# GpSimd, VectorE and TensorE share the work anew in a two-part attention kernel, and the front is put in another order

### What does this kernel compute?

```python
xn = _layernorm(x, axis=-1)                      # x: (8, 512, 128)
s = _L0_attn_ref(xn, Wq, bq, Wdown, bdown, Wup, bup, Wout, bout)
g = _silu(_L0_ffn_ref(xn, ...))
x = x + s * g
...
# _L0_attn_ref: 16 heads of 8; q, k, v projected, q and k rotated
att = jnp.einsum('bthd,btgd->bthg', q, k) / jnp.sqrt(jnp.float32(Dh))
att = jax.nn.softmax(att, axis=-1)
out = jnp.einsum('bthg,btgd->bthd', att, v)
return out.reshape(B, T, D) @ Wout + bout
...
# _L0_ffn_ref: 4 key/value groups of 4 query heads, over the axis of 8
scores = jnp.where(causal, jnp.einsum('bgqsd,bgtd->bgqst', qb, kb) * scale, min)
ao = jnp.einsum('bgqst,bgtd->bgqsd', jax.nn.softmax(scores, axis=-1), vb)
h1 = hidden_states + ao @ proj_weight.T
ln2 = _layer_norm(h1, ln2_weight, ln2_bias)
# router, top 2 of 8 experts, capacity, two matmuls with gelu, scatter back
return h1 + moe_out
```

### Which lines change?

The lists of TensorE and ScalarE in the front put all four tiles' projections ahead of the first attention block. The exponentials have three buffers in turn where they had two, and the value products of odd tiles go to a second place. GpSimd makes the value products of units 2 to 5 (before: 4 to 6) and the second score halves of batches 3 to 7 (before: 4 to 6), that of batch 3 ahead of its expert loop. TensorE sums both score halves of batch 2. The experts wait for the differences of batch 2 where they waited for those of batch 1. In the diff, lines that only replace a buffer index `par` by `u % 3` are left out.

```diff
-TURNS = [(kind, int(h), g) for kind, h in ("z0", "z1", "z2", "x0", "z3", "b0", "x1", "b1", "x2", "x3", "b2", "b3") for g in range(2)]
+TURNS = [(kind, int(h), g) for kind, h in ("z0", "z1", "z2", "z3", "x0", "b0", "x1", "b1", "x2", "x3", "b2", "b3") for g in range(2)]
 PIECES = [("qkv", h, j) for h in range(TT) for j in reversed(range(S // 2))] 
...
-POOL_UNITS = (4, 5, 6)
-PLACED = (0, 1, 3)
+POOL_UNITS = (2, 3, 4, 5)
+PLACED = (0, 3)
...
-TURNED_SCORES = ((0, 0), (0, 1), (1, 0), (1, 1))
+TURNED_SCORES = ((0, 0), (0, 1), (1, 0), (1, 1), (2, 0), (2, 1))
-POOL_SCORES = {4: 0, 5: 1, 6: 3}
+POOL_SCORES = {3: -1, 4: 0, 5: 2, 6: 4, 7: 6}
...
-COPY_AFTER = {0: 5, 2: 6}
+COPY_AFTER = {0: 5, 2: 6, 4: 7}
...
-        def value_to(par, t):
-            at = 4 * UNIT + (t * S - t * (t - 1) // 2) * D
-            return room(prod, at, (S - t) * QH, G, HD)[:, :, 2 * par:2 * par + 2, :].rearrange("p m l d -> p l m d")
-        def values_from(s, t):
-            at = 4 * UNIT + (t * S - t * (t - 1) // 2 + s - t) * D
-            return prod[:, at:at + D]
+        def values_at(h, t):
+            at = (t * S - t * (t - 1) // 2) * D
+            if h % 2 == 0:
+                return prod, 4 * UNIT + at
+            return (qkv_h[:, 0].rearrange("p s c -> p (s c)"), at - S * D) if t else (flat, 5120)
+        def value_to(h, par, t):
+            return room(*values_at(h, t), (S - t) * QH, G, HD)[:, :, 2 * par:2 * par + 2, :].rearrange("p m l d -> p l m d")
+        def values_from(h, s, t):
+            of, at = values_at(h, t)
+            return of[:, at + (s - t) * D:at + (s - t + 1) * D]
         grid = 2 * S * S * QH
         sc = score[:].rearrange("p l m -> p (l m)")[:, 0:grid].rearrange("p (l m t) -> p l m t", l=2, t=S)
-        sc2 = [score[:].rearrange("p l m -> p (l m)")[:, (1 + i) * grid:(2 + i) * grid].rearrange("p (l m t) -> p l m t", l=2, t=S) for i in range(2)]
+        sc2 = [score[:].rearrange("p l m -> p (l m)")[:, (1 + i) * grid:(2 + i) * grid].rearrange("p (l m t) -> p l m t", l=2, t=S) for i in range(3)]
         ssum = [hsum[:, i, :].rearrange("p (l m) -> p l m", l=2) for i in range(2)]
...
         def piece_bank(k):
-            return (PIECE_BANK, PIECE_BANK_2)[k % 2] if k < S else PIECE_BANK
+            return (PIECE_BANK, PIECE_BANK_2)[k % 2]
         def bank_free(k):
...
                 dve.wait_ge(W["s_max"], u + 1)
-                units_made(dve, max(u - 1, 0))
-                V.tensor_tensor(sc2[par], sc, smax.unsqueeze(3).broadcast_to([P, 2, S * QH, S]), ALU.subtract).then_inc(W["s_diff"], 1)
+                units_made(dve, max(u - 2, 0))
+                V.tensor_tensor(sc2[u % 3], sc, smax.unsqueeze(3).broadcast_to([P, 2, S * QH, S]), ALU.subtract).then_inc(W["s_diff"], 1)
             def values_of_unit(u):
                 h, par = u // 2, u % 2
...
                 if u in POOL_UNITS:
                     return
                 dve.wait_ge(W["s_norm"], u + 1)
-                if h:
-                    dve.wait_ge(W["turned"], turn_of("b", h - 1, 1)[0])
+                if h >= 2:
+                    dve.wait_ge(W["turned"], turn_of("b", h - 2, 1)[0])
                 dve.wait_ge(W["v_placed"], PLACED.index(h) + 1)
...
                 turned_before(s, p)
+                if (s, p) in TURNED_SCORES and p:
+                    wait_past(dve, "pv_summed", 2 * (s - 1))
                 for i in range(2):
...
             turn_twice_normed(1)
-            project_rows(1, (3, 2, 1, 0))
+            project_rows(1, (3, 2))
             turn_twice_normed(2)
+            project_rows(1, (1, 0))
             project_rows(2, (3, 2))
+            turn_twice_normed(3)
+            project_rows(2, (1, 0))
+            project_rows(3, (3, 2, 1, 0))
             pe.wait_ge(W["consts_in"], n_consts)
             M.matmul(bank[5][0:LAT, 0:D], C["wdown"][:], less0, start=True, stop=True)
             M.transpose(bank[5][:, D:2 * D], C["wproj"][:], C["identf"][:]).then_inc(W["lat_ready"], 1)
-            pe.wait_ge(W["piece_kept"], S)
+            pe.wait_ge(W["piece_kept"], len(PIECES))
             M.matmul(bank[6][:, 0:D], less0, C["wq"][:], start=True, stop=False)
...
                         for t in range(s + 1):
-                            i = M.matmul(dst[:, s % TT * P:(s % TT + 1) * P], values_from(s, t), C["identf"][:], is_transpose=True, start=(t == 0), stop=(t == s))
+                            i = M.matmul(dst[:, s % TT * P:(s % TT + 1) * P], values_from(h, s, t), C["identf"][:], is_transpose=True, start=(t == 0), stop=(t == s))
                     i.then_inc(W["turned"], 1)
             def project_block(h):
...
-            project_rows(2, (1, 0))
             turn_normed(0)
-            turn_twice_normed(3)
             turn_block(0)
-            project_rows(3, (3, 2))
             project_block(0)
-            project_rows(3, (1, 0))
             turn_normed(1)
             turn_block(1)
+            project_block(1)
             turn_normed(2)
-            project_block(1)
             turn_normed(3)
             def expert(e):
...
             pe.wait_ge(W["k_kept"], 1)
+            project_q(0)
             turn_block(3)
-            project_q(0)
             project_block(3)
...
             project_q(3)
+            turn_scores(4)
+            turn_scores_back(4)
+            turn_scores(5)
             attention_out(0)
+            turn_scores_back(5)
             project_v(2)
             project_q(4)
             turn_sums(1)
             sum_values(1, 0)
             sum_values(1, 1)
-            pe.wait_ge(W["row_diff"], 2)
+            pe.wait_ge(W["row_diff"], 3)
             pe.wait_ge(W["index_done"], 2)
...
             twice_normed(1)
+            twice_normed(2)
             keep_z(1)
             exponentials_of_unit(0)
-            keep_qkv(1, (3, 2))
-            twice_normed(2)
-            keep_qkv(1, (1, 0))
+            keep_qkv(1, (3, 2, 1, 0))
             keep_z(2)
             exponentials_of_unit(1)
             keep_qkv(2, (3, 2))
+            twice_normed(3)
+            keep_qkv(2, (1, 0))
+            exponentials_of_unit(2)
+            keep_z(3)
+            keep_qkv(3, (3, 2, 1, 0))
...
-            exponentials_of_unit(2)
-            keep_qkv(2, (1, 0))
-            place_values(1)
-            twice_normed(3)
+            exponentials_of_unit(3)
             keep_normed(0)
-            keep_z(3)
-            exponentials_of_unit(3)
             keep_block(0)
             normed(1)
-            keep_qkv(3, (3, 2))
+            keep_normed(1)
+            place_values(3)
             exponentials_of_unit(4)
-            keep_qkv(3, (1, 0))
-            keep_normed(1)
+            normed(2)
             exponentials_of_unit(5)
             keep_block(1)
-            normed(2)
             keep_normed(2)
-            exponentials_of_unit(6)
-            place_values(3)
             normed(3)
             keep_normed(3)
+            exponentials_of_unit(6)
             second_roots(*FIRST_TILES, 1)
...
             exponentials(1)
+            copy_q(3)
+            keep_scores(4)
+            keep_scores(5)
+            keep_attention(0)
             copy_q(4)
             widen_share(1)
-            keep_attention(0)
             keep_share(1)
...
             def value_products(u):
                 pool.wait_ge(W["s_norm"], u + 1)
-                pool.wait_ge(W["turned"], turn_of("b", h - 1, 1)[0])
+                if h >= 2:
+                    pool.wait_ge(W["turned"], turn_of("b", h - 2, 1)[0])
...
+            for s in [i for i, after in POOL_SCORES.items() if after < 0]:
+                score_products(s)
             pool.wait_ge(W["zero_rows"], 16 * S)
```

More of the change, by code:

```diff
@@ L502, in values_of_unit @@
                 dve.wait_ge(W["s_exp"], u + 1)
-                V.tensor_reduce(ssum[par], sc2[par], AX_X, ALU.add).then_inc(W["s_sum"], 1)
+                V.tensor_reduce(ssum[par], sc2[u % 3], AX_X, ALU.add).then_inc(W["s_sum"], 1)
                 dve.wait_ge(W["s_sum"], u + 1)
@@ L506, in values_of_unit @@
                 dve.wait_ge(W["s_rsum"], u + 1)
-                V.tensor_tensor(sc2[par], sc2[par], srcp[par].unsqueeze(3).broadcast_to([P, 2, S * QH, S]), ALU.mult).then_inc(W["s_norm"], 1)
+                V.tensor_tensor(sc2[u % 3], sc2[u % 3], srcp[par].unsqueeze(3).broadcast_to([P, 2, S * QH, S]), ALU.mult).then_inc(W["s_norm"], 1)
                 if u in POOL_UNITS:
@@ L515, in values_of_unit @@
                 for t in range(S):
-                    i = V.tensor_tensor(value_to(par, t),
-                                        sc2[par][:, :, t * QH:, t].unsqueeze(3).broadcast_to([P, 2, (S - t) * QH, HD]),
+                    i = V.tensor_tensor(value_to(h, par, t),
+                                        sc2[u % 3][:, :, t * QH:, t].unsqueeze(3).broadcast_to([P, 2, (S - t) * QH, HD]),
                                         v[:, t, 2 * par:2 * par + 2].unsqueeze(2).broadcast_to([P, 2, (S - t) * QH, HD]), ALU.mult)
```

(9 more changed lines are left out.)

### Where does the old version spend its time?

How to read it: one execution, slowest core, us unless ns; L and a number is a source line. 1 busy time by engine, 2 the same in 40 slices (tenths; PEclk the granted TensorE clock), 3 DMA queues, 4 the chain that set the end, 5 groups by cost and what they waited for, 6 DMA issues and landing times.

```text
span 410.1 us, 5444 instructions
## 1 busy us (share of the span) xinstructions
PE 296.7 (72%) x1851; PEld 252.3 (62%) x1851; DVE 355.8 (87%) x523; ACT 187.6 (46%) x411; POOL 254.6 (62%) x280
## 2 busy tenths in 40 slices
PE   0767377641727874969079789999999989989890
PEld 0755267541727763969058568787969659668740
DVE  4979959959796989759999999999899999996666
ACT  2666463257551335441013527556572666551050
POOL 2199853583187776777437270387798777775351
PEclk9959576885686995687769969999999999999996
DMA  7399980000001111111290312121422321111936
GB/s 198 74 241 220 282 244 2 2 0 0 0 20 54 53 54 46 53 55 53 80 297 1 104 55 70 47 88 50 139 79 66 112 71 53 45 54 46 326 111 179
DMA packets 53722, 38.15 MB, mean 93 GB/s; under 512 B 5497, under 2 KB 50366, under 8 KB 53694
## 3 DMA queue, kind: packets, MB, share of 16 engines
q1 hardware_dynamic: 49086, 28.25, 26.8%
q0 software_dynamic: 4608, 9.54, 6.9%
HBM read 16.55 MB, written 21.23 MB: 92 GB/s over the span
## 4 chain that ended last, share of the span: by engine, by line
DVE 48%; PE 17%; POOL 12%; issue 12%; ACT 5%; SPq 4%; DMA 1%; DVEq 0%; POOLq 0%; ACTq 0%
DVE prod L321 12%; DVE prod L313 9%; DVE score L690 9%; POOL prod L1449 7%; PE banks L888 5%; PE banks L1003 3%; PE banks L907 3%; POOL prod L1457 2%; POOL expert_rows L1531 2%; DVE score L675 2%; DVE prod L516 2%; PE banks L1046 2%; DVE prod L310 2%; SPq L341 2%; DVE stat L425 2%
## 5 line engine op out<-in xcount | busy, mean ns | idle before, releaser
L1531 POOL DMA_INDIRECT expert_rows<-flat,to_at x80 | 79.2, 989 | 34.8 <-issue 21.2
L321 DVE TENSOR_TENSOR prod<-score,banks 128x2048 f32<-128x2048 f32 x32 | 71.0, 2268 | 10.6 <-PE banks L1003 7.1
L1046 PE MATMUL banks<-c_identf,prod 128*128 128x128 f32 x512 | 60.2, 281 | 5.1 <-DVE prod L321 5.1
L1046 PEld LDWEIGHTS banks<-c_identf,prod 128*128 128x128 f32 x512 | 58.6, 146 | 6.1 <-DVE prod L321 6.1
L1449 POOL TENSOR_TENSOR prod<-rows_all,block_kv 128x64 f32<-128x64 f32 (+3 forms) x64 | 48.4, 789 | 17.1 <-DVE score L492 13.7
L981 PE MATMUL banks<-flat 128*128 128x512 f32 (+1 forms) x96 | 37.6, 533 | 5.6 <-ACT flat L1350 2.9
L313 DVE TENSOR_TENSOR prod<-banks,qkv_h 128x2048 f32<-128x2048 f32 x18 | 40.3, 2281 | 0.7 <-DVE score L690 0.7
L313 POOL TENSOR_TENSOR qkv_h<-block_kv,qkv_h 128x2048 f32<-128x2048 f32 x6 | 28.0, 4694 | 20.3 <-DVE score L675 17.4
L690 DVE TENSOR_REDUCE score<-prod 128x512 f32<-128x4096 f32 x9 | 39.8, 4420 | 0.3
L888 PE MATMUL banks<-c_identf,prod 128*128 128x128 f32 x144 | 24.4, 351 | 20.7 <-DVE prod L516 13.7
L990 PE MATMUL banks<-flat 128*128 128x128 f32 x320 | 37.0, 275 | 0.0
(11 more groups left out here) (206 smaller groups left out, 589.4 us busy)
## 6 DMA issues: line engine op xcount, KB each, us to landing
slot_rows<-prod SPq DMA_DIRECT2D x20, 264.0 KB, 7.6
flat<-slot_rows SPq DMA_DIRECT2D x16, 264.0 KB, 3.3
expert_rows<-prod SPq DMA_DIRECT2D x8, 512.0 KB, 6.4
flat<-expert_rows SPq DMA_DIRECT2D x8, 512.0 KB, 7.5
xn_all<-in_x SPq DMA_DIRECT2D x4, 512.0 KB, 4.8
flat<-in_w SPq DMA_DIRECT2D x16, 128.0 KB, 2.3
out<-rows_all SPq DMA_DIRECT2D x7, 256.0 KB, 3.2
expert_rows<-flat,to_at POOLq DMA_INDIRECT x80, 2.2
```

What stands on the lines that cost most here:

```text
L321: return eng.tensor_tensor(value_pair(a // 2)[:, a % 2, :].rearrange("p (g h d) -> p g h d", g=H, h=H), p.rearrange("p h g -> p g h").unsq ...
L1046: i = M.matmul(head_bank(s, p)[:, a * P:(a + 1) * P], value_pair(p)[:, a % 2, g * D:(g + 1) * D], C["identf"][:], is_transpose=True, start ...
L1531: Q.indirect_dma_start(expert_d, bass.IndirectOffsetOnAxis(ap=to_at[:, e % 3, a:a + 1], axis=0), ye[:, e % 2, a, :], None).then_inc(ye_out ...
```

### What were the times without the change?

| what | before |
|---|---|
| median of 3 runs | 407.85 us |
| profiled execution, its own time | 411.88 us |
| its span in the trace | 410.1 us |
| mean granted TensorE clock | 0.859 of full speed |
| VectorE (DVE) busy | 355.8 us, 87% |
| TensorE (PE) busy | 296.7 us, 72% |
| GpSimd (POOL) busy | 254.6 us, 62% |
| ScalarE (ACT) busy | 187.6 us, 46% |
| chain that ended last | DVE 48%, PE 17%, POOL 12%, issue 12%, ACT 5% |

### What did the forecast say?

VectorE, GpSimd and TensorE were taken to alternate in the front, with VectorE and TensorE nearly full behind 220 us. The sum was 407.85 - 12.5 (behind the front) + 7.5 (later front) = 403 us, 8 times in 10 between 393 and 412.

### What happened to the run time?

Change in run time: +0.63%.

| what | before | after |
|---|---|---|
| median of 3 runs | 407.85 us | 410.02 us |
| range of the runs | 407.58 to 407.90 us | 409.99 to 411.02 us |
| profiled execution, its own time | 411.88 us | 411.02 us |
| its span in the trace | 410.1 us | 409.0 us |
| VectorE busy | 355.8 us | 334.6 us |

The ratio after to before is 1.0063, with a 95% interval of 1.0039 to 1.0087: the change makes the kernel slower by 0.6%.

What follows compares the result with a forecast made beforehand.

Steps and rivals of the forecast that it cites:

- VectorE's relief: Head attention: batch 2 loses two reduces of 4.42 us, batches 3 and 7 two products each of 2.28 us, together 18 us.
- The front's wait: Front: VectorE waits 11.6 us for unit 2, made by GpSimd behind the last key products; before, it waited 4.85 us.
- The second block's turn: Front: this turn (5.82 us), begun at 75.84 us before, needs unit 3 and can't begin before about 90 us.
- The front's end: End of the front: estimated 5 to 10 us later, counted as 7.5 us in the sum.
- Projecting first and moving units: Front: earlier projections give 3 to 4 us back; units 2 and 3 on GpSimd (5.57 us each) delay VectorE.
- What comes off behind the front: Behind 185 us: 11 to 14 us off, about 6 from batch 2's saving, 5 to 8 from TensorE's waits on VectorE.
- The way to the other side: Second block's residual 10 us late, passed on by full TensorE gaining about 5 us: 413 us; slower by over 0.2%: 0.30.

### Why was the prediction wrong?

The prediction was 403 us, with 393 to 412 us as its range, and "faster" as the likelier side. The kernel took 410.02 us instead of 407.85. The step that failed is the 11 to 14 us that were to come off in branch `s` and the experts, behind the front: hardly any came off, because VectorE had to wait for two score halves that GpSimd makes late. (A half is the score products of two of a batch's four row tiles; a unit, in the front, is half a row tile of branch `g`'s attention.) With the halves of batches 6 and 7 one expert earlier in GpSimd's list, and nothing else altered, the changed kernel ran at 0.9800 of the kernel before instead of 1.0063, about 11 us faster. A second loss lay in the front, in the units given to GpSimd: with units 4 to 6 there as before (instead of 2 to 5) the changed kernel ran at 0.9725. With both of these altered it ran at 0.9474.

**VectorE's relief: right in size.** It was put at 18 us: two reduces of 4.42 us and four products of 2.28 us. VectorE's busy time fell by 21.2 us in all, and all of it lies behind the front (228.3 for 249.7 us). In the front it stayed at 106 us although one unit's value products left it, because one small product of the second residual took 4.59 us where it had taken 0.22 us before. Five traces with this front have 4.59 to 4.62 us there; why, no run shows.

**The front's wait: right.** The prediction said that VectorE would wait 11.6 us in the front for unit 2, as GpSimd makes it behind the last key products. It waited 11.04 us. The second block's turn was said to begin not before about 90 us and began at 87.81 us. By the rows used, unit 3, which that turn needs, would have been made only at 96 us (78.74 + 6.07 + two times 5.57); but GpSimd began the last key products at 69.99 us and not at 78.74, more than the 3 to 4 us that the earlier projections were to give. The front's end was put 5 to 10 us later. It came 4.05 us later in the pair of traces, 1.3 to 2.4 us in others, and with the front of the change alone the kernel ran at 1.0083 of the kernel before, 3.4 us, so the delay reaches the end.

**Projecting first and moving units: both mis-sized, the other way round.** The prediction gave the new order 3 to 4 us. Alone, with GpSimd's units as before, the new order (with its third buffer and second value place) brought the head attention's first products from 133.19 to 122.04 us and the kernel to 0.9736. So 11 us of gain lay in the front. Giving GpSimd units 2 to 5 instead of 4 to 6 turned it into a loss: with them the first products start at 134.50 to 137.24 us, 12 to 15 us later, where the prediction's sum had some 11 us (7.5 us, and the 3.5 given back). That its sum for the front came out near the measured delay is partly luck, since gain and cost were both larger than counted. The place of the work is part of that cost: with only unit 2's value products moved ahead of the last key products, the changed kernel ran at 0.9897.

**What comes off behind the front: the step that failed.** The prediction took 11 to 14 us off: about 6 us as batch 2's saving brings the experts forward, and 5 to 8 us from TensorE's waits on VectorE. Up to the sixth expert this looked true: the experts ran 9.2 us ahead of the trace of before, although the front was 4 us late (3.5 to 4.7 us of the 9.2 may be that trace's own slow stretch). But the sum treated the halves given to GpSimd as free. They are not: a half takes 9.0 us there, and it stands in a list in which the scatters of an expert take some 13 us. The Trainium skill, page "GPSIMD Engine Reference", section "Engine selection", puts elementwise work with two inputs on GpSimd at about twice VectorE's time; the trace agrees, with 4629 ns against 2280 ns for a product of the same shape. For the halves of batches 6 and 7 VectorE waited 5.60 and 9.45 us, TensorE waited 3.02 and 3.55 us behind it, and was granted a lower clock on top (0.50 of full speed from 324 to 328 us). Of the 9.2 us, 0.55 were left where the sums of batch 6 begin (369.87 against 370.42 us).

The timed runs say the same. With the front of before, the new head attention alone ran at 0.9947, about 2 us off and not 11 to 14. On the new front with GpSimd's units as before it brought nothing (0.9725 with it, 0.9736 without), but with the two halves one expert earlier it brought 2.7%, about 11 us (0.9474). So the forecast size was there to be had, and the late halves took it.

That the place and not the amount of GpSimd's work did this is shown: the same work with the two halves one expert earlier gave 0.9800 instead of 1.0063, and VectorE's wait for batch 7 fell from 9.45 to 0.80 us. Handing only batch 7's half back to VectorE, which adds 4.5 us there, gave 0.9838.

**The way to the other side.** The prediction named a late second block passed on by a full TensorE while only 5 us are gained, 413 us. The first half of that is what happened; the reason for the small gain was another engine, GpSimd, and not TensorE's own load. With the two halves one expert earlier and units 4 to 6 on GpSimd as before, TensorE's list was still the same, and the kernel took 389.15 us.

**What stays open.** Three things came together in the new order of the front: the projections first, the third buffer of exponentials and the second place for value products. They were not tried one by one, so it isn't known which of them carries the 11 us. The kernel with batch 2's scores back on VectorE ran at 1.0189, between the two expectations for it; its trace has a wait of TensorE of 6.39 us for VectorE's sums where the whole change has 3.55, and why it is longer was not followed further.

### What carries over to other kernels?

Before work is moved to an engine that has time left on average, read that engine's own list: what stands ahead of the moved piece, when its inputs are ready and when its output is wanted. GpSimd, busy for 62% of the span before and 68% after, delivered one piece 9 us late. When a change with several parts comes out near zero, run its parts and move the suspected pieces within their lists one by one: here a net loss of 0.6% hid a gain of 5%.

### What did the runs show of the hardware that had not been expected?

A short wait of TensorE came with a loss of clock that cost time of its own. In the stretch from 320 to 324 us, which holds most of a wait of 3.02 us, TensorE was busy for 1.25 us and was granted 0.74 of full speed; from 324 to 328 us it was granted 0.50, and eight matmuls that took 1.16 us at full clock took 2.08 us. The seventh expert started 20.03 us behind the sixth, against 15.08 us in the trace of before and 14.31 us with the two halves one expert earlier; by estimate, the 2 to 3 us that the wait doesn't account for are in large part the lower clock. A second stretch, 364 to 368 us, was granted 0.71 after the wait of 3.55 us; the trace of before had 1.00 in it, behind a wait of 1.75 us. With batch 7's half back on VectorE the wait of 3.02 us for batch 6 stayed and the granted clock fell to 0.50 behind it, while the later wait was gone and every stretch of 4 us from 328 to 368 us had 1.00; with both halves earlier and both waits gone, every such stretch from 300 to 368 us had 1.00.
